# A three-layer message-passing network: useless TensorE products ahead of the units, counting ahead of the first chunk, and two fetched tiles in 14 in the narrow windows

### What is the reference?

```python
h = relu(layernorm(x)); h = relu(h @ lin_in_w + lin_in_b)
for i in range(3):
    e   = relu(edge_attr @ w1[i] + b1[i])              # 200000 x 32
    w_e = (e @ w2[i] + b2[i]).reshape(-1, 32, 32)
    msg = einsum('eh,eho->eo', h[src], w_e)            # 200000 x 32
    agg = segment_sum(msg, dst) / max(count(dst), 1)   # 6250 x 32
    h   = relu(agg + h @ root_w[i] + root_b[i])
x = x + decoder(h @ lin_out_w + lin_out_b)
```

### Which lines change?

Three things. Ahead of the units of each half segment, once their PSUM banks are free (`evac`) and before the masked rows are waited for (`xm_done`), TensorE now runs 3, 2, 2 or 4 products (by window) of the identity with 224 columns of a constant, in fp32; their sums are never read, as the units overwrite them. The counting of the first layer stands ahead of the first chunk in place of after the second window. And `RATES` is 2 in the third and fourth window, so that there a batch of two tiles is fetched by TensorE in every segment, GpSimd gathers 12 tiles in 14, and two batches in place of none stand ahead of the third window's first chunk.

```diff
--- before.py
+++ after.py
@@ -51,6 +51,8 @@
 GRING = SEGS * SUBS
 XRING = 2
 XRINGS = [2, 2, 4, 4]
+
+EXTRA = [3, 2, 2, 4]
 HE_SEGS = CHUNKS * SEGS + 2
 
 
@@ -58,8 +60,7 @@
 WINDOWS = [(0, 11, 4), (11, 19, 3), (19, CHUNKS - 1, 2), (CHUNKS - 1, CHUNKS, 2)]
 
 
-RATES = [0, 1, 1, 1]
-COUNT_AFTER = 1
+RATES = [0, 1, 2, 2]
 RECIP_IN = 2
 NGMAX = 4
 WMAX = JN * NGMAX
@@ -147,6 +148,7 @@
 
 PAIRS = len(paired_tiles())
 KEYS = 2 * P
+EXTRA_W = 224
 PAIR_W = -(-PAIRS * KEYS // P)
 
 
@@ -1112,6 +1114,8 @@
                         dve.wait_ge(he_mid, n + 1)
                         he_low(n)
                     dve.wait_ge(iota_set, 1)
+                    if counting:
+                        count_dve(dve)
                     for k, (first, end, ng) in enumerate(WINDOWS):
                         w = JN * ng
                         for n, slots in enumerate(primers(k)):
@@ -1170,9 +1174,13 @@
                                 nc.vector.drain()
                                 nc.vector.reciprocal(into_r, into_r)
                         scatter_dve(dve, k, *spans[k])
-                        if counting and k == COUNT_AFTER:
-                            count_dve(dve)
                     next_windows()
+
+                def extra_products(bank, n):
+
+                    for _ in range(n):
+                        nc.tensor.matmul(ps[:, bank, 0:EXTRA_W], ident[:, :], iota_g[:, 0:EXTRA_W],
+                                         start=True, stop=True)
 
                 def he_products(slot):
                     for a in range(SUBS):
@@ -1192,6 +1200,8 @@
                         if n:
                             pe.wait_ge(he_split, n)
                         he_products(n)
+                    if counting:
+                        count_pe(pe)
                     for k, (first, end, ng) in enumerate(WINDOWS):
                         per = BANK_UNITS[ng]
                         for n in range(len(primers(k))):
@@ -1211,9 +1221,9 @@
 
                                 for q in range(SUBS):
                                     n = s * SUBS + q
+                                    pe.wait_ge(evac, i * GRING + (n + 1))
+                                    extra_products(2 * q, EXTRA[k])
                                     pe.wait_ge(xm_done, i * GRING + (n + 1 + GRING))
-
-                                    pe.wait_ge(evac, i * GRING + (n + 1))
                                     xb = xm_slot(k, n)[:, 0:PARTS * SUB * JN * ng * PW].bitcast(BF16).rearrange(
                                         "p (a u c) -> p a u c", a=PARTS, u=SUB * ng)
                                     for u in range(SUB * ng):
@@ -1247,8 +1257,6 @@
                                                         mk[:, h, 0:CHUNK * ng], start=h == 0, stop=h == K1 - 1)
                             last.then_inc(contr_done, 1)
                         scatter_pe(pe, k, end, *spans[k])
-                        if counting and k == COUNT_AFTER:
-                            count_pe(pe)
 
                 def he_high(slot):
                     nc.scalar.activation(hp[:, slot, 0, :, 0:HID], he, ACT.Relu).then_inc(he_act, 1)
@@ -1265,6 +1273,8 @@
                         he_high(n)
                         act.wait_ge(he_r1, n + 1)
                         he_middle(n)
+                    if counting:
+                        count_act(act)
                     for k, (first, end, ng) in enumerate(WINDOWS):
                         per = BANK_UNITS[ng]
                         for n, slots in enumerate(primers(k)[:1]):
@@ -1302,8 +1312,6 @@
                             nc.scalar.copy(msg_t[:, :, bass.ds(i * CHUNK, CHUNK)], sums[:, 0:2, :]
                                            ).then_inc(r_done, 1)
                         scatter_act(act, k, *spans[k])
-                        if counting and k == COUNT_AFTER:
-                            count_act(act)
             stage_end()
 
         for layer in range(LAYERS):
```

### What does the profiler show before the change?

How to read it: one execution, slowest core, us unless ns; L and a number is a source line. 1 busy time by engine, 2 the same in 40 slices (tenths; PEclk the granted TensorE clock), 3 DMA queues, 4 the chain that set the end, 5 groups by cost and what they waited for, 6 DMA issues and landing times. The chain is left out here.

```text
span 5969.3 us, 223106 instructions
## 1 busy us (share of the span) xinstructions
PE 4517.4 (76%) x98826; PEld 4202.0 (70%) x98826; DVE 4205.2 (70%) x5504; ACT 1348.1 (23%) x2283; POOL 4271.6 (72%) x4546
## 2 busy tenths in 40 slices
PE   4777778887876677777778787667777778887776
PEld 4777777776766577777777776557777777777765
DVE  7777767776765677777677776557777767776655
ACT  2222222222221222222222221122222222222212
POOL 5777776775777577777677777757777767776774
PEclk7887788887776778787888877768878787877777
DMA  2111111111111211111111111121111111111111
GB/s 71 29 29 29 30 30 32 34 34 26 35 35 33 52 29 29 30 29 32 28 34 33 32 34 31 31 51 29 30 30 29 30 27 34 33 34 33 35 33 42
DMA packets 276875, 200.42 MB, mean 34 GB/s; under 512 B 131475, under 2 KB 274182, under 8 KB 275462
## 3 DMA queue, kind: packets, MB, share of 16 engines
q0 software_dynamic: 144000, 110.88, 12.9%
q1 hardware_dynamic: 131974, 75.06, 4.6%
HBM read 179.17 MB, written 6.42 MB: 31 GB/s over the span
## 5 line engine op out<-in xcount | busy, mean ns | idle before, releaser
L854 POOL DMA_INDIRECT xg<-node_table,idx x4500 | 4254.3, 945 | 1529.3 <-issue 1348.9
L1222 PE MATMUL ps<-hp,work 128*128 128x33 bf16 x86688 | 2470.2, 185 | 1057.6 <-DVE work L1144 1000.2
L1222 PEld LDWEIGHTS ps<-hp,work 128*128 128x128 bf16 x86688 | 2403.7, 102 | 1194.3 <-issue 904.7
L1144 DVE TENSOR_TENSOR work<-xg,ps 128x1792 uint32<-128x1792 uint32 (+2 forms) x2016 | 3074.7, 1579 | 219.5 <-DMA xg<-node_table,idx 190.2
L1286 ACT COPY mk<-ps 128x462 f32<-128x462 f32 (+1 forms) x1128 | 929.1, 907 | 3174.6 <-PE ps L1222 3150.4
L1246 PE MATMUL ps<-mk,w 128*128 128x224 f32 (+2 forms) x5544 | 1015.8, 353 | 125.3 <-ACT mk L1286 125.3
L1246 PEld LDWEIGHTS ps<-mk,w 128*128 128x128 f32 x5544 | 983.2, 222 | 144.6 <-ACT mk L1286 67.9
L867 DVE SCALAR_TENSOR_TENSOR ps<-ps,hp 128x448 f32<-128x448 f32 x342 | 214.1, 626 | 883.3 <-ACT hp L1254 868.8
L1179 PE MATMUL ps<-w,ea 113*128 113x224 f32 x1368 | 438.1, 453 | 124.3 <-issue 62.7
L898 PE MATMUL ps<-key_oh,tab_pe 128*128 128x256 bf16 x3978 | 488.5, 286 | 40.1 <-DVE key_oh L889 38.3
L898 PEld LDWEIGHTS ps<-key_oh,tab_pe 128*128 128x128 bf16 x3978 | 405.5, 103 | 122.3 <-DVE key_oh L889 31.1
(11 more groups left out here) (137 smaller groups left out, 725.4 us busy)
## 6 DMA issues: line engine op xcount, KB each, us to landing
xg<-node_table,idx POOLq DMA_INDIRECT x4500
ea<-ea_t SPq DMA_DIRECT2D x342, 112.0 KB
keys<-key_rows SPq DMA_DIRECT2D x204, 64.0 KB
w<-w_b SPq DMA_DIRECT2D x3, 2112.0 KB, 15.1
idx<-src_t SPq DMA_DIRECT2D x337, 7.0 KB, 5.4
node_table<-mk SPq DMA_DIRECT2D x9, 384.0 KB, 2.5
local<-local_of_edge SPq DMA_DIRECT2D x2, 832.0 KB, 4.6
mk<-x_rows SPq DMA_DIRECT2D x1, 1664.0 KB, 6.3
```

The costliest lines, as they stand in the source:

```text
L854: nc.gpsimd.indirect_dma_start(out=xg[:, s * SUBS + q, t, :], out_offset=None, in_=table, in_offset=bass.IndirectOffsetOnAxis(ap=idx[:, s, ...
L1144: last = nc.vector.tensor_tensor(slot[:, a * SUB * w * PW:(a + 1) * SUB * w * PW].rearrange("p (t w c) -> p t w c", t=SUB, w=w), xg[:, n, ...
L1222: last = nc.tensor.matmul(ps[:, 2 * q + u // per, (u % per) * K1:(u % per + 1) * K1], xb[:, a, u, :], hp[:, s, b, q * SUB + t, :], start=m ...
```

### How fast was the old version?

| | |
|---|---|
| median of 3 runs | 5953.6 us (5951.37 to 5962.45) |
| profiled execution | 5971.1 us, span 5969.3 us |
| mean granted TensorE clock | 0.788 |
| GpSimd (POOL) busy | 4271.6 us, 72% |
| TensorE (PE) busy | 4517.4 us, 76% |
| VectorE (DVE) busy | 4205.2 us, 70% |
| ScalarE (ACT) busy | 1348.1 us, 23% |

### What was predicted before the run?

The prediction took GpSimd's gathers to bound the kernel: 135 us from fewer gathers plus 20 from moved counting, less 70 (50 kept by TensorE, 20 for extra and idle batches), gave 85 us faster, 5869 us; predicted 5870, range 5795 to 5990.

### Did it help?

The edit cost 1.7% of the run time.

The changed kernel takes 6062.7 us (median of 4; the kernel before beside it 5958.0). The ratio is 1.0168, 95% interval 1.0148 to 1.0189: **slower by 1.7%**, about 100 us. GpSimd gathers 108 tiles less and TensorE's granted clock rises from 0.788 to 0.941, and yet the time grows.

What follows compares the result with a forecast made beforehand.

Steps and rivals of the forecast that it cites:

- Step 1: Whole kernel: GpSimd's 4500 gathers at 1.25 us, 5616 of 5969 us, set the pace; 108 fewer save 135 us.
- Step 2: Narrow windows: TensorE, with added fetches and products, needs slightly more than GpSimd's 12/13 and keeps 50 us of the gain.
- Step 3: Ahead of the third window and in the last chunk: a second batch and two idle batches cost 20 us.
- Step 4: First layer's start: counting ahead of the first chunk overlaps the first gathers and saves another 20 us.
- Step 5: On TensorE: useless products mostly fill waits, raise the granted clock and shorten contraction, edge products and fetches; no separate size.
- The strongest case for slower: Third window: clock stays near 0.8, TensorE becomes the pace; about 6030 us; slower overall had chance 0.21.

### Why was the prediction wrong: the fetches cost TensorE more than they spare, and GpSimd was rarely the pace?

**The main cause.** The changed kernel is 1.7% slower because the second tile that TensorE fetches in each segment of the narrow windows costs more on TensorE than it spares on GpSimd. With one tile of 14 fetched again and all else as changed, the kernel took 5931 us, 0.5% faster than before; the second tile alone is worth 131 us the wrong way. The forecast's sum had it as a gain of 65 us (135 for the gathers, less 50 and 20). With only 3 of the 39 products of each fetch batch in those windows it took 5915 us, 148 us below the changed kernel, so it is TensorE's own products. A batch takes 4.43 us of TensorE at full clock, and half a batch a segment is added.

**Step 1, GpSimd sets the pace: wrong, and the step on which 135 us rested.** It was read from GpSimd's own times: 4500 gathers of 1.25 us, nearly the span, and only 162 us of waits for VectorE. But GpSimd works ahead into a ring of eight slots, so a busy GpSimd does not show that the others wait for it. What shows its hold is the consumer's wait: VectorE waited 190 us for gathered rows in the whole kernel before, 153 of them in the later chunks of the third windows, where a chunk took 65.0 us, which is 52 x 1.25. The second to fourth chunks there took 51 to 60 us: behind the scatter the ring was full, and the other engines ran it down at their own speed. So a tile less for GpSimd could shorten only the later chunks. Even with 36 of the 39 products of each fetch batch left out, the two tiles in 14 brought 16 us over one tile (5915 against 5931 us), and 54 us where GpSimd's waits for indices were removed as well (5877 us), not 135. The saving in the third windows was there, 40 us over the three layers, but the transitions into them took 34 us of it back. In the second window, which kept its one tile, a chunk took about 65 us too, as long as its 52 gathers, and VectorE waited for none of them; the traces do not say which of the two held it.

**Step 2, TensorE gives back 50 us: right mechanism, far too small.** The sum did see that twice the fetches, the folds and the products come close to the stretch. What it missed is where TensorE stands in the stretch: in the second layer the changed kernel goes through the third window at 61.5 us a chunk from its second chunk on, with TensorE waiting 0.9 us in a segment of 12.4, so the fast chunks behind the scatter are gone and GpSimd's 60 us is hardly reached. The third window lost 33 us over the three layers, where a gain was forecast.

**Step 3, 20 us for the second batch ahead of the window and the idle batches of the last chunk: about a fifth of what was lost there.** In the second and third layers the transition from the second to the third window (the scatter and the first chunk behind it) grew by 24 and 21 us; in the first by 1, from which 25 of counting had left. That is 71 us, and the fourth window, with its two idle batches and its slower segments, took 23 more. The two batches stand one behind the other, with one-hots, products and masks each waiting for the last, 20 us without a unit, where one batch had taken 10. VectorE's share of a batch, for which the sum had no term, counts here: with 36 of TensorE's 39 products left out the transitions were still 11 us a layer longer than with one fetched tile. Before, VectorE waited for no gathered rows at the start of that window, so there was no wait for GpSimd that this could have filled.

**Step 4, the counting ahead of the first chunk saves 20 us: about 5.** With one fetched tile the transition became 25.3 us shorter and the end of the first chunk 20.6 us later. The forecast took the first gathers to be the wait at the start; VectorE waited only 8.4 us for them in the first chunk before, and 25 us of counting were put in front of its masks. In the first window behind it a chunk took 72.3 us in the first layer, where 56 gathers take 70, and VectorE waited for none.

**Step 5, the useless products raise the clock and shorten TensorE's work: held.** The granted clock of the whole kernel went from 0.79 to 0.94. Without any product the changed kernel took 6106 us, 43 us more. With products in the first two windows alone it took 6103 us, and in the second layer the clock of the third window was 0.90 in place of 0.98. Which window the 43 us belong to is not shown: without any product the first windows were 51 us longer in the trace and the third windows 10 us, while with products in the first two windows alone the third windows were 24 us longer, and the first window of the third layer 36 us, with no change of its own. The sum had nothing for the first window, which in the changed kernel's trace was 33 us shorter than before over the three layers. The Trainium skill says in "TensorE: Matmul & The Clock Gate", Part 1 on the HAM clock gate, that TensorE is throttled by default and that activity lifts the throttle; the traces agree, with 0.75 before and 0.98 after in the third window of the second layer, where TensorE was busy 73% and 90% of the time.

**What was ruled out.** GpSimd waited 186 us for its indices in the changed kernel (10 before), as SyncE's loads of keys (of which VectorE makes the one-hots for TensorE's fetches) stand ahead of them in one queue. With the keys loaded from another queue the waits fell to 19 us and the time stayed, 6071 us. Once 36 of the 39 products of each fetch batch were out of the way the same move brought 38 us (5915 to 5877): a second limit, hidden behind the first.

**The way the other side was told.** The strongest case for slower had TensorE as the pace of the third window and gave 6030 us, but by a clock that stays near 0.8. TensorE did become the pace, with the clock at 0.98.

### What carries over to other kernels?

Before moving work off an engine that fills a ring, look at how long its consumer waits for it, stretch by stretch, and not at how busy it is: here the waits were 190 us, while gathers and their issue filled 94% of the span. Price the moved work on the engine that takes it, with what it needs at the start of a window, where a full ring lets the consumers run at their own pace. And try the parts of a combined change one by one: here two were worth 0.5% together, and the third cost 2.2%.

### What was not expected of the hardware?

Products of no use paid even where TensorE had little wait left. In the third window of the second layer 224 instructions of them were busy 54.8 us; without them the fetches (1092 instructions both times) were busy 157.1 us in place of 125.7 and waited for 43.5 us in place of 24.4, and seven chunks of the window took 435.2 us in place of 430.4. Whether the 0.9 us wait for one-hots ahead of each fetch is what lowers the clock in their absence was not tried by itself.
